# Last head's scores before the first batch's context gate, and that gate split around the last values

## The edit

The gate of batch 0 leaves its place after step 30, so that the scores of step 31 follow step 30 directly. The gate has two halves, one for each block of 128 output channels, with 4 products of 256 columns in each. The first half now stands behind the scores of step 31, the second behind the values of the last four heads. The signal to ScalarE comes with the second half. Batch 1's gate stays whole and where it was.

```diff
-            def input_gate(b):
-                dst = bank("wg", b)
-                for e in range(NB):
+            def input_gate(b, es=range(NB)):
+                dst = bank("wg", b) if 0 in es else bank_of["wg", b]
+                for e in es:
                     for k in range(2 * NB):
                         if e == 0 and k == NB:
                             wait(pe, ctx_ready, b, 1)
                         last = mm(dst[:, T * e:T * e + T], wg[:, k, blk(e)],
                                   x1t[b][:, k, :] if k < NB else ctx_t[:, k - NB, :], start=(k == 0),
                                   stop=(k == 2 * NB - 1))
-                last.then_inc(pe_wg.sem, 1)
+                if NB - 1 in es:
+                    last.then_inc(pe_wg.sem, 1)
...
-                           29: [lambda: hidden(0)], 30: [lambda: input_gate(0)]}
+                           29: [lambda: hidden(0)]}
...
+            input_gate(0, (0,))
             for k in range(NB):
                 values(1, 3, k)
-
+            input_gate(0, (1,))
             sums_natural(1)
             soma_of(0)
             modulators(0)
```

## The computation

```python
# layer 0: attention of seq2 over seq1, plus each row's own key and value
q = (seq2 + b_self) @ Wq + bq ; k = (concat(seq1 + b_prev, seq2 + b_self)) @ Wk + bk
v = concat(seq1, seq2) @ Wv + bv
weights = softmax(concat(q . k[:l1] * SCALE (masked), q . k[l1:] * SCALE))     # 16 heads of 16
x = x + (weights @ v) @ Wo + bo                                               # this is x1
# layer 1, on x1
ctx = causal_ema(x, tau_ctx)
wg = sigmoid(concat(x, ctx) @ Wg.T + bg)          # the context gate
gated = x * wg
h1 = gelu(x @ Wn1.T + bn1) ; mod = 0.5 + sigmoid(h1 @ Wn2.T + bn2)
temporal = sum_d blend_d * causal_ema(gated * mod_d, tau_d)                    # 16 traces
out = (gelu(x @ Wsoma.T + bsoma) * sigmoid(temporal @ Wtemp.T + btemp)) @ Wout.T
x = x + layernorm(out) * gamma + beta
```

## The kernel as it stood

| What | us |
|---|---|
| median of 3 runs | 120.65 (120.61 to 120.95) |
| profiled execution, its own time | 120.31 |
| its span on the slowest core (core 2) | 118.5 |
| spans of the 8 cores | 117.0 to 118.5 |
| PE busy | 99.9 (84%) |
| DVE busy | 79.8 (67%) |
| ACT busy | 52.4 (44%) |
| POOL busy | 46.3 (39%) |

### One profiled run, no edit

The page is one execution under the profiler, slowest core; times in us unless marked ns, Lnnn a source line. Parts: engine busy times, 40 slices in busy tenths (PEclk is TensorE's granted clock), DMA queues, the critical chain, the costliest instruction groups (busy, mean ns, idle before and its releaser), DMA issues.

```text
span 118.5 us, 1938 instructions; the slowest of 8 cores (117.0 to 118.5 us)
## 1 busy us (share of the span) xinstructions
PE 99.9 (84%) x674; PEld 73.0 (62%) x674; DVE 79.8 (67%) x187; ACT 52.4 (44%) x106; POOL 46.3 (39%) x66
## 2 busy tenths in 40 slices
PE   5939968589799697999999995979999999899820
PEld 1318958378597463443667482857878978798500
DVE  2556696997978946976398950648984286719581
ACT  4946648730237646687665604574130411020200
POOL 6679564549000300000499300044557836632020
PEclk9995899855999999999999999999999999999999
DMA  2988489899606600000000000000000000000202
GB/s 56 181 272 218 96 251 235 125 276 228 166 9 171 183 10 3 0 4 0 10 0 0 0 0 6 0 0 0 0 3 0 0 8 0 0 0 0 89 0 89
DMA packets 6902, 7.96 MB, mean 67 GB/s; under 512 B 1525, under 2 KB 4871, under 8 KB 6893
## 3 DMA queue, kind: packets, MB, share of 16 engines
q1 hardware_dynamic: 6433, 7.35, 25.3%
q0 software_dynamic: 352, 0.45, 1.5%
q10 hardware_dynamic: 108, 0.05, 0.2%
HBM read 4.04 MB, written 0.52 MB: 39 GB/s over the span
## 4 chain that ended last, share of the span: by engine, by line
PE 46%; DVE 22%; issue 11%; DMA 6%; ACT 5%; POOL 5%; POOLq 1%; SPq 1%; DVEq 0%
PE o_bank L507 7%; PE x_bank L381 5%; PE m_bank L474 5%; PE s_bank L494 5%; DMA x2t<-in_x2t 5%; PE o_bank L381 4%; POOL qk_room L1372 4%; DVE row_max L983 4%; PE m_bank L552 3%; PE x_bank L390 3%; DVE x_rest L932 2%; DMA q_stack<-top_t 2%; DVE qf L1041 2%; PE o_bank L390 2%; PE m_bank L381 2%
## 5 line engine op out<-in xcount | busy, mean ns | idle before, releaser
L983 DVE TENSOR_REDUCE row_max<-m_bank 128x2 f32<-128x512 f32 x32 | 21.1, 688 | 5.2 <-PE m_bank L474 4.8
L773 ACT ACTIVATE probs<-s_bank 128x512 f32<-128x512 f32 x29 | 16.9, 598 | 10.5 <-PE s_bank L494 9.6
L474 PE MATMUL m_bank<-k_stack,q_stack 97*128 97x256 bf16 x64 | 13.6, 298 | 2.8 <-DVE row_max L983 1.9
L494 PE MATMUL s_bank<-q_stack,k_stack 100*128 100x256 bf16 x58 | 10.8, 276 | 1.3 <-ACT probs L773 1.0
L507 PE MATMUL o_bank<-probs,v_ones 128*32 128x256 f32 x128 | 10.0, 390 | 0.7 <-ACT probs L773 0.7
L1363 POOL TENSOR_TENSOR state_in<-far_in,mod_n 128x512 f32<-128x512 f32 (+1 forms) x4 | 4.6, 1165 | 12.5 <-DVE mod_n L1055 12.5
L1372 POOL TENSOR_TENSOR qk_room<-qk_room 128x448 f32<-128x448 f32 (+2 forms) x6 | 5.9, 976 | 7.1 <-DVE qk_room L1084 7.0
L474 PEld LDWEIGHTS m_bank<-k_stack,q_stack 97*128 97x128 bf16 x64 | 5.2, 106 | 5.1 <-DVE row_max L983 3.1
L494 PEld LDWEIGHTS s_bank<-q_stack,k_stack 100*128 100x128 bf16 x58 | 4.2, 99 | 6.3 <-ACT probs L773 2.9
L419 PE MATMUL o_bank<-warm 128*128 128x512 bf16 x20 | 6.7, 502 | 1.4 <-DVE warm L1149 1.4
L1381 POOL TENSOR_SCALAR soma_room<-blend,pow_col 128x256 f32<-128x256 f32 x2 | 0.9, 477 | 17.9 <-DVE blend L1212 17.9
(11 more groups left out here) (281 smaller groups left out, 272.7 us busy)
## 6 DMA issues: line engine op xcount, KB each, us to landing
q_stack<-qk_room SPq DMA_DIRECT2D x12, 128.0 KB, 4.7
k_stack<-qk_room SPq DMA_DIRECT2D x9, 128.0 KB, 4.2
x2t<-in_x2t SPq DMA_DIRECT2D x2, 258.0 KB, 5.8
xt<-in_xt SPq DMA_DIRECT2D x2, 258.0 KB, 6.4
wg<-in_wg SPq DMA_DIRECT2D x1, 512.0 KB
out<-result SPq DMA_DIRECT2D x2, 256.0 KB, 2.1
k_stack<-qk_room POOLq DMA_DIRECT2D x3, 128.0 KB, 3.4
soma_room<-in_wq SPq DMA_DIRECT2D x1, 256.0 KB, 3.0
```

Source lines behind the costliest of these rows:

```text
L474: last = mm(dst[:, T * t:T * t + T], q_stack[b][rows, slot(h), blk(t)], k_stack[b][rows, slot(h), :], start=True, stop=True)
L494: last = mm(dst[:, T * k:T * k + T], k_stack[b][rows, slot(h), blk(k)], q_stack[b][rows, slot(h), :], start=True, stop=True)
L773: fn(probs[:, h % 8, :, :], halves(bank_of[f"a{h}", b]), ACT.Exp, scale=SCALE).then_inc(probs_ready.sem, 1)
L983: v.reduce_max(row_max[b][:, :, h], halves(bank_of[f"m{h}", b]), AX.X).then_inc(max_ready.sem, 1)
```

## A guess before measuring

PE was taken to set the time around the change, with the gate's halves covering its stops of 0.69 and 0.72 us: 120.65 - 1.41 = 119.24, rounded up to 119.3 us for small losses, range 118.8 to 119.9.

## On the chip

The edit saved 1.7% of the run time.

The changed kernel took 118.54 us (median of 6 runs, 118.19 to 118.94) against 120.63 us before (6 runs, 120.25 to 121.33). The ratio is 0.9833, with a 95% interval of 0.9801 to 0.9864: 2.0 us less, and between 1.6 and 2.4. Ratios and their intervals leave out single slow runs, in which the cores of one die took over 1% longer at a lower granted clock or the time lay over 1.5% above the fastest, and they are not the ratios of the two medians. The predicted range began at 118.8, so the time lies outside it, on the fast side. The profiled execution took 118.59 us, with a span of 116.8 us on core 0; before it was 120.31 and 118.5 us.

A forecast was written before the change was run, and what follows sets the result against it.

The forecast's parts named there:

- two waits for ScalarE: PE around batch 0's gate: stops of 0.69 us for the last head's weights and 0.72 us for the copied sums.
- The sum: Whole kernel: nearly all 1.41 us of PE's idle time reaches the end, 120.65 - 1.41 = 119.24 us.
- The last head's weights: ScalarE, before the last values: made under the gate's first half, about 1.8 us, which covers PE's 0.69 us stop.
- the copied sums: Before the transposes of batch 1's sums: copied under the gate's second half, about 1.8 us, which covers PE's 0.72 us stop.
- The gate's last product: End of batch 0's gate on PE: about 72.6 instead of 71.2 us, with values and last scores now ahead.
- the 6 forecast: Between the gate's end on PE and ScalarE taking it up at 78.94 us: some 6 us left.
- The context: The gate's second pair of inputs: done at 67.35 us, before the gate's first half reaches it.
- ScalarE's table load: ScalarE, 1.28 us: begins about 2.5 us earlier, ends near the gate's end, before the modulators need what follows.
- The rival: Denser late stretch: two slices at half the granted clock give back about 2.96 us, 122.2 us; chance of slower 0.03.

## Afterwards

### Why the prediction was right in direction and too small

The prediction held that PE sets the time here, that the gate's two halves cover two waits for ScalarE, and that the 1.41 us of those waits reach the end: 119.3 us, with 118.8 to 119.9 as the range. Measured were 118.54 us, below the range.

**The main cause of the gain is the two stops that PE no longer makes.** From the last values ahead of the gate to the soma product behind it PE needed 7.91 us before and 6.33 us after, on every core: 1.58 us less. With the last scores alone moved ahead of a whole gate, the stretch shrank by 0.84 us and the kernel took 119.40 us; with the second half of the gate alone moved behind the last values, by 0.74 us and 119.62 us. By their ratios to a kernel before of 120.40 us these are 0.95 us less (0.66 to 1.23) and 0.65 us less (0.31 to 0.99). The spans, averaged over the eight cores and the runs behind the ratios, are sharper: 0.77 us less, 0.75 us less and, with both stops gone, 1.69 us less (117.69 to 116.00, by an estimate good to 0.14 us either way).

**The step that failed is the size of the stops.** The sum took them as PE's idle time, 0.69 + 0.72 = 1.41 us; they were worth 1.58 us. Beside the idle time, PE's busy time in the stretch also fell, from 6.51 to 6.33 us, with the same work. Here are the rows of the kernel before that show it: three of PE, and the weights of the last head on ScalarE. The gate runs on from its first row to the last scores; between these and the soma product stand the last values, from 72.15 us, and the transposes of the sums, from 73.94.

```profile
67.52 1.13 PE L552 MATMUL m_bank<-x1t,wg 128*128 128x256 f32 x4
...
71.08 0.38 PE L494 MATMUL s_bank<-q_stack,k_stack 100*128 100x256 bf16 x2
...
74.86 1.89 PE L381 MATMUL x_bank<-x1t,wsoma 128*128 128x256 f32 x8
```

```profile
71.50 0.60 ACT L773 ACTIVATE probs<-s_bank 128x512 f32<-128x512 f32 x1 [3.84 <-PE s_bank L494]
```

A matmul ahead of a stop shows its whole length, while in a stream the next one starts before it ends: the two score products are listed with 0.38 us ahead of the stop, but with the gate right behind them their follower started after 0.23; the last 16 value products are listed with 1.07, and the next product started after 1.00 in the stream. ScalarE took up the last scores 0.42 us after they began before the change and 0.43 after it, so they were ready no sooner; PE only stopped waiting for them. From start to start, the stops are worth 0.84 us (scores, 1.07 to 0.23) and 0.79 us (values, 1.79 to 1.00), and the transposes behind the second stop took 0.05 less. Laying the last values between the halves gives back 0.10: the gate takes 3.66 us from start to start instead of 3.56, and written in two calls with nothing between them it still took 3.56. That makes 0.84 + 0.79 + 0.05 - 0.10 = 1.58, and a forecast of 120.63 - 1.58 = 119.05 us, where the sum by idle time alone gave 119.24. So the wrong size explains 0.17 us of the 0.70 by which that sum missed the median, and 0.28 if the 1.69 us of the mean spans are taken; it would not by itself have put the time outside the range.

The Trainium skill, "TensorE: Matmul & The Clock Gate", section "Step-by-step: what each phase is for", says that the drain of one matmul overlaps the fill of the next, and that a matmul with nothing behind it cannot hide its drain. The trace agrees: 0.38 against 0.23 us for the same pair of products. The Trainium skill, "Perfetto Trace Analysis", section "Tensor Engine Instruction (MATMUL, LD_WEIGHTS)", adds that the profiler estimates a matmul's end instead of observing it; here idle time, which is reckoned from those ends, came out 0.17 us short of the start-to-start gain.

**The range was too narrow for what a pair of timings shows.** Even with 1.58 us the forecast is 0.5 us above the measured median. Timed again beside its parts, the changed kernel took 118.87 us, which is inside the range, and was 1.65 us faster (ratio 0.9863, 0.9825 to 0.9900), where the first comparison gave 2.0 (0.9833, 0.9801 to 0.9864); the kernel before then took 120.40 us in 27 runs, and 120.63 in the 6 of the first comparison. The changed kernel's spans, averaged over the eight cores, were 116.00 us both times. So that its time fell below the range is for the most part luck in the slowest core of a few runs, and no second gain. The part ahead of the gate, which the change leaves alone, took 65.3 to 67.2 us on the eight cores of one execution, and the slowest core sets the time; from there to the end its cores agree to about 0.1 us. What makes the part ahead vary is not shown: the core with the lowest granted clock between 20 and 30 us, 0.66, was the one with 67.2, but two cores at 0.83 came at 65.3 and 66.5. In the profiled pair that part was 66.95 and 66.92 us, and there the device times differ by only 1.72 us. That the 0.23 us between the two medians of the kernel before is scatter too fits all of this, but it is not shown, as its first six runs have no spans of single cores.

**What held.** The last head's weights were ready 1.0 us and the copied sums 1.1 us before PE wanted them, so each half covers its wait. The gate's last product is listed up to 72.54 us (72.6 forecast), and ScalarE came to it at 77.33, so the later gate cost nothing. That left 4.8 us and not the 6 forecast, because ScalarE itself came 1.6 us earlier than before. The context was done at 67.33 us, before the first half asked for it. ScalarE's table load ended at 72.58 and the hidden layer at 73.06, 2 us before PE's modulators at 75.07. Behind the soma product nothing gave the gain back: 43.64 us to the end before, 43.55 after.

**The rival did not come.** Two slices at half clock in the denser stretch would have made 122.2 us. The two slices that the prediction saw in the middle of the run lie in fact between 23.7 and 29.6 us, in its first quarter. The granted clock was 1.00 throughout the stretch around the gate on the slowest core before and after. Behind it, it was 1.00 before and 0.97 after, with 43.64 and 43.55 us no loss in time; it fell only behind 105 us, where it was 0.89.

### What to carry to other kernels

Where an in-order engine stops twice for a short chain on another engine, a block of ready work that can be cut in two can be laid into both gaps, and first one checks when the block's own result is next taken up: here 5 us later than it was made. Size such a stop from the start of the last instruction ahead of it to the start of the first behind it, less what those instructions take in a stream, and not from the idle time that the profile lists. And a range for a kernel whose slowest core changes from run to run needs the width of two timings of the same order; the spans averaged over all cores and runs told 1.7 from 2.1 us where the time of the slowest core could not.

### What the runs showed of the hardware

PE's products with 32 columns in the stationary operand (the values, 128*32 in the rows) beside products with 128 (the gate) cost about 0.1 us at a change from one to the other: the first four gate products took 1.13 us behind values and 1.03 behind scores, and the last four of the first half held PE for 0.95 us from start to start when values followed, while those of the second half, ahead of the transposes, held it for 0.87. The whole gate before had one such change, at its start; its two halves have two, behind the first and ahead of the second, which is most of the 0.10 us that the values between them cost. Whether it is the width or something else in which values and gate differ that costs this, no run here separates.
